# A Mamba-2 block with two layer norms on 8 cores: cached weight loads cut in two, and a PSUM bank given free at its evacuation

## The chip, the cores and the metric

The kernel runs on all 8 cores of one Trainium2 chip. Each core gets one of the 8 sequences of the batch and all weights; nothing is exchanged between cores. The metric is the device time of the slowest core in microseconds.

## The reference

For each sequence of 2048 tokens (width 4096), in the reference's own words cut to what matters:

```python
zxbcdt = hidden_states @ in_proj_w.T          # [2048, 18560]: z 8192, xBC 10240, dt 128
xBC = silu(causal_conv1d(xBC, conv_w, k=4) + conv_b)
# x (128 heads x 64), B, C (8 groups x 128): chunked state-space scan, chunks of 256
y = (Y_diag + Y_off) + D * x
y = y * silu(z)
y = y * rsqrt(mean(y * y) + EPS) * norm_w
attn = hidden_states + y @ out_proj_w.T
x = layernorm(hidden_states + attn)
# 4 experts with rank-16 factors A, B: router, top 2, gates
x = layernorm(x + ffn(x, router_w, A, B))
```

## The kernel before

The tokens go through in 4 blocks of 512 (`tt` 0 to 3). A block has these stages, one after the other on TensorE:

1. Load of the hidden states as bf16 and their transposition to `r1_xt`.
2. Input projection of the conv channels and of dt: 81 tiles of 128 output channels (`f` 64 to 144), each 32 matmuls of 128x128 by 128x512 into one PSUM bank `pm[buf]`, with `buf` alternating between 0 and 1. `acquire_win` (L389) brings a tile's weights into `winT[buf]` (half of `r3_w`). `inproj_ftile` (L421) issues the 32 matmuls; the first of them waits for the weights, the transposed states and the token `t_pm[buf]` of the bank. Then follows a chain on DVE and ACT: cast from PSUM to `r0_xbc` (`t_ev`), Identity with the last conv tap on ACT, three long `scalar_tensor_tensor` steps, three short ones at the edge and one small copy on DVE, and Silu on ACT (`t_si`, L490). All of them go through one buffer, `convtmp`.
3. The state-space scan, 2 chunks of 64 head pairs, in small matmuls; it uses `r3_w` for its own tiles and loads nothing from the weight caches.
4. Input projection of z: 64 tiles of the same kind (`f` 0 to 63, L799), evacuated by one Silu on ACT, with a gating product on DVE and a one-column matmul for the sum of squares. Its first two weight loads wait for the last matmuls of the scan (`t_zwaits`), since they go to `r3_w`.
5. Output projection: 32 tiles (`dmt`, L949), each 64 matmuls into `pm[buf]`, with weights in `woasm[buf]` (half of `r2_big`), brought by `acquire_wout` (L861).
6. Layer norm, router, experts, second layer norm, output.

Block 0 (`pass1`) loads weights as f32, transposes them on TensorE (PSUM banks `pdk`), casts them on DVE, and stores them as bf16 in DRAM, in `win_cache` ([145, 128, 4096]) and `wout_cache` ([32, 128, 8192]). Blocks 1 to 3 load them from there, one DMA for a tile, 1 MB and 2 MB: the `else` branches of the two functions. The load for tile i waits for the matmuls of tile i-2, which used the same buffer.

What sets the order: every engine runs its list in program order (`replay`, L1242). A list entry may wait on semaphores first, and each wait is an instruction of its own in that engine's queue. A wait that an earlier one of the same engine already covers is dropped. Each operation on DVE, ACT and POOL waits for the one before it on its engine. All weight loads and stores stand on SP's queue; the hidden states are loaded by POOL (stage 1) and ACT (stage 6). Each buffer has its own semaphore for loads (`w0`, `w1`, `wo0`, `wo1`), counted up by 16 for each DMA.

Of the kernel before, what the change touches and what calls it, by code (L numbers as in the profile page):

```python
# [61 lines left out]
def build_program():  # L62
# [16 lines left out]
    win_cache = nc.dram_tensor("win_cache", [NF, 128, DM], BF16, kind="Internal").ap()  # L79
    wout_cache = nc.dram_tensor("wout_cache", [NK, 128, DI], BF16, kind="Internal").ap()  # L80
# [6 lines left out]
    with ExitStack() as ctx:  # L87
# [62 lines left out]
        woasm = [r2[:, 0:8192], r2[:, 8192:16384]]  # L150
        x1fm = r2
        x1fmk = x1fm.rearrange("p (k t) -> p k t", t=TT)
        winT = [r3[:, 0:4096], r3[:, 4096:8192]]
# [38 lines left out]
                "xs0", "xs1", "w0", "w1", "cwin0", "cwin1",  # L192
                "img0", "img1", "st0", "st1",
                "wq0", "wq1", "wo0", "wo1", "cwout0", "cwout1",
                "xr", "ob"]
        sems = {n: ctx.enter_context(nc.semaphore(n)) for n in semn}
        blk = ctx.enter_context(nc.Block())

        def dma(queue, stream, out, in_, waits=(), **kw):
            def fn(eng, out=out, in_=in_, kw=kw):  # L200
                return eng.dma_start(out=out, in_=in_, **kw)  # L201
            return P.add(queue, fn, waits=waits, inc=stream, incn=16)
# [20 lines left out]
        def tr(out, in_, waits=(), inc=True):  # L223
            p = in_.shape[0]
            idt = identf if in_.dtype == F32 else identb
            def fn(eng, out=out, in_=in_, p=p, idt=idt):
# [18 lines left out]
                waits=[tk])  # L245
        tk = op("gpsimd", "affine_select", out=e4, in_=e4, compare_op=ALU.is_ge,
                fill=0.0, base=15, pattern=[[-1, 64]], channel_multiplier=16,
                waits=[tk])
# [9 lines left out]
        for ci, cv in enumerate(cvals):  # L258
# [7 lines left out]
                     waits=[t_row1])  # L266
        t_rowd = dma("sync", "rowd", row_d[0:1, 2048:4096], rowbuf[0:1, 0:2048],
                     waits=[t_rowd])
        t_rowd = dma("sync", "rowd", row_d[1:2, 0:2048], rowbuf[0:1, 2048:4096],
                     waits=[t_rowd])  # L270
        t_rowd = dma("sync", "rowd", row_d[1:2, 2048:4096], rowbuf[0:1, 2048:4096],
                     waits=[t_rowd])
# [6 lines left out]
                    waits=[t_al])  # L279
        t_aneg = op("vector", "tensor_scalar_mul", acol, acol, -1.0, waits=[t_aexp])  # L280
        t_dmm = mm(pm[0][:, 0:128], onesf1, rowbuf.bitcast(F32)[0:1, 0:128],
                   waits=[t_drow, tok_setup])
# [68 lines left out]
        for tt in range(min(NT, _NT_LIM)):  # L351
# [6 lines left out]
            for ts in range(4):  # L358
                w = []
# [29 lines left out]
            def acquire_win(f, buf, wprev, extra=()):  # L389
                if pass1:  # L390
                    w = list(extra) + ([wprev] if wprev else [])
                    tn = dma("sync", "w%d" % buf, wnat32[buf],
                             w_in[f * 128:(f + 1) * 128, :], waits=w)
                    evs = []
                    for kg in range(8):
                        tts = []
                        for k4 in range(4):
                            k = kg * 4 + k4
                            w2 = [tn]
                            if len(evs) >= 2 and k4 == 0:  # L400
                                w2.append(evs[-2])
                            tts.append(tr(pdk[kg % 2][:, k4 * 128:(k4 + 1) * 128],
                                          wnat32[buf][:, k * 128:(k + 1) * 128],
                                          waits=w2))
                        evw = list(tts)
                        if kg == 0 and t_cache_win[buf] is not None:
                            evw.append(t_cache_win[buf])
                        evs.append(op(
                            "vector", "tensor_copy",
                            winT[buf].rearrange("p (k c) -> p k c", c=128)[:, kg * 4:(kg + 1) * 4, :],  # L410
                            pdk[kg % 2].rearrange("p (k c) -> p k c", c=128)[:, 0:4, :],
                            waits=evw))
                    t_cache_win[buf] = dma("sync", "cwin%d" % buf, win_cache[f],
                                           winT[buf], waits=[evs[-1]])
                    return evs[-1]
                else:
                    w = list(extra) + ([wprev] if wprev else [])
                    return dma("sync", "w%d" % buf, winT[buf], win_cache[f],
                               waits=w)

            def inproj_ftile(buf, wk, pm_extra):  # L421
                mm_w = [wk, t_xt_done] + pm_extra
                t = None
                for k in range(NK):
                    t = mm(pm[buf][:, 0:TT], winT[buf][:, k * 128:(k + 1) * 128],
                           xtk[:, k, :], waits=mm_w if k == 0 else (),
                           inc=(k == NK - 1), start=(k == 0), stop=(k == NK - 1))
                return t
# [9 lines left out]
            for idx, f in enumerate(range(XBCF0, DTF + 1)):  # L438
                buf = idx % 2
                extra = []  # L440
                if idx <= 1:
                    if tok_r3_free is not None:
                        extra.append(tok_r3_free)
                    if pass1 and tok_r2_free is not None:
                        extra.append(tok_r2_free)
                    if pass1 and tt == 0:
                        extra.append(t_rowd)
                wk = acquire_win(f, buf, t_win_used[buf], extra=extra)
                t_g32 = inproj_ftile(buf, wk, [t_pm[buf]])
                t_win_used[buf] = t_g32  # L450
                if f == DTF:
                    t_dt_evac = op("vector", "tensor_copy", dtt, pm[buf][:, 0:TT],
                                   waits=[t_g32, conv_last])
                    t_pm[buf] = t_dt_evac
                else:
                    j = f - XBCF0
                    xtile = r0j[:, j, :]
                    w_ev = [t_g32]
                    if idx == 0 and tok_r0_free is not None:
                        w_ev.append(tok_r0_free)  # L460
                    t_ev = op("vector", "tensor_copy", xtile, pm[buf][:, 0:TT],
                              waits=w_ev)
                    tl = tailb[:, j * 3: j * 3 + 3]
                    w0 = cw_all[:, j * 4:j * 4 + 1]
                    w1 = cw_all[:, j * 4 + 1:j * 4 + 2]
                    w2c = cw_all[:, j * 4 + 2:j * 4 + 3]
                    w3 = cw_all[:, j * 4 + 3:j * 4 + 4]
                    t_c0 = op("scalar", "activation", out=convtmp, in_=xtile,
                              func=AF.Identity, bias=cb_col[:, j:j + 1], scale=w3,
                              waits=[t_ev, t_cwl])  # L470
                    t_c1 = op("vector", "scalar_tensor_tensor", convtmp[:, 1:TT],
                              xtile[:, 0:TT - 1], w2c, convtmp[:, 1:TT],
                              ALU.mult, ALU.add, waits=[t_c0])
                    t_c2 = op("vector", "scalar_tensor_tensor", convtmp[:, 2:TT],
                              xtile[:, 0:TT - 2], w1, convtmp[:, 2:TT],
                              ALU.mult, ALU.add, waits=[t_c1])
                    t_c3 = op("vector", "scalar_tensor_tensor", convtmp[:, 3:TT],
                              xtile[:, 0:TT - 3], w0, convtmp[:, 3:TT],
                              ALU.mult, ALU.add, waits=[t_c2])
                    t_b0 = op("vector", "scalar_tensor_tensor", convtmp[:, 0:3],  # L480
                              tl, w0, convtmp[:, 0:3], ALU.mult, ALU.add,
                              waits=[t_c3])
                    t_b1 = op("vector", "scalar_tensor_tensor", convtmp[:, 0:2],
                              tl[:, 1:3], w1, convtmp[:, 0:2], ALU.mult, ALU.add,
                              waits=[t_b0])
                    t_b2 = op("vector", "scalar_tensor_tensor", convtmp[:, 0:1],
                              tl[:, 2:3], w2c, convtmp[:, 0:1], ALU.mult, ALU.add,
                              waits=[t_b1])
                    t_tl2 = op("vector", "tensor_copy", tl, xtile[:, TT - 3:TT],
                               waits=[t_b2])  # L490
                    t_si = op("scalar", "activation", out=xtile, in_=convtmp,
                              func=AF.Silu, waits=[t_tl2])
                    t_pm[buf] = t_si
                    conv_last = t_si
            t_wk_last = t_win_used[0]

# [364 lines left out]
            def acquire_wout(dmt, buf, wprev, extra=()):  # L861
# [73 lines left out]
                    return last  # L935
                else:
                    w = list(extra) + ([wprev] if wprev else [])
                    return dma("sync", "wo%d" % buf, woasm[buf], wout_cache[dmt],
                               waits=w)

            t_wo_used = [None, None]
            t_opfm_free = [None, None]
# [6 lines left out]
            for it_o in range(n_dmt + 1):  # L949
              if it_o < n_dmt:  # L950
# [3 lines left out]
                if dmt <= 1:  # L954
                    extra += t_zwaits
                    if pass1:
                        extra.append(t_zmm_last)
                        extra += [t for t in t_cache_win if t is not None]
                wk = acquire_wout(dmt, buf, t_wo_used[buf], extra=extra)
                if _OSUB == "acq":  # L960
                    t_wo_used[buf] = wk
                    t_lnm_done = None
                    continue
                mm_w = [wk, t_gate_last, t_pm[buf]]
                t_mmo = None
                for f in range(NFD):
                    t_mmo = mm(pm[buf][:, 0:TT],
# [311 lines left out]
```

How the kernel before makes its waits and increments, by code:

```python
            def body(eng):  # L1243
                waited = {}
                for (fn, waits, incinfo) in P.steps[name]:
                    for (s, v) in waits:
                        if waited.get(s, 0) < v:
                            eng.wait_ge(sems[s], v)
                            waited[s] = v
                    ins = fn(eng)
                    if incinfo is not None:
                        s, n = incinfo
                        ins.then_inc(sems[s], n)
```

## Time and profile before

| | us |
|---|---|
| runs shown: median of 3 | 12431.63 |
| runs shown: lowest, highest | 12424.7, 12924.56 |
| the profiled execution, its device time | 12429.29 |
| its span on the slowest core (core 6) | 12427.4 |
| spans of the 8 cores | 12397.4 to 12427.4 |
| granted TensorE clock, mean of each core | 0.798 to 0.799 |

The profile is of one execution. Its span runs from the first to the last instruction on core 6, 1.9 us less than the device time. A granted clock of 1.00 is 2.4 GHz, 0.50 is 1.2 GHz, and values between are means over a stretch. In the rows below, L220 is the line in `mm` by which every matmul is issued, L227 that of every transposition, L208 that of every operation of DVE, ACT and POOL, and L201 that of every DMA. So a group is told by its tiles: `pm<-r_xt,r_w` are the matmuls of stages 2 and 4, `pm<-r_xbc,r_big` those of stage 5, and `r_w<-win_cache` and `r_big<-wout_cache` the cached weight loads. PEld is TensorE's weight read, which overlaps its matmuls. "issue" as a releaser means that the engine waited for nothing that the profile shows.

### The profile page before, as it was taken

What the parts mean: (1) busy time and instruction counts of PE and PEld (TensorE: products, weight loads), DVE (VectorE), ACT (ScalarE), POOL (GpSimd) and SP (SyncE); (2) the same over time, 40 slices, a digit from 0 to 9 for tenths busy, and PEclk for the clock granted to TensorE, in tenths of its full rate; (3) what the DMA queues carried; (4) which work ended last, traced back from release to release, by engine and by line L of the source; (5) the groups of instructions that cost most, each with busy time, mean ns of one, the idle gap of its engine ahead of it and who ended that gap; (6) DMA issues with size and microseconds to landing.
All of it is one profiled execution on the core that took longest, in us unless ns stands there. A gap on an engine that the chain in (4) does not pass through costs nothing.

```text
span 12427.4 us, 155243 instructions; the slowest of 8 cores (12397.4 to 12427.4 us)
## 1 busy us (share of the span) xinstructions
PE 9748.6 (78%) x46320; PEld 4726.8 (38%) x46320; DVE 4438.1 (36%) x10608; ACT 2285.0 (18%) x4518; POOL 1660.0 (13%) x2144
## 2 busy tenths in 40 slices
PE   1666667977777777469999992999999659999993
PEld 0333333444444444224444441444444324444441
DVE  1444445533333223345551103555310145551103
ACT  0000002410002223212340002124300112341002
POOL 1000003710000000000470000007400000371000
PEclk9888886578887676679659995995699879759996
DMA  2334341034443333234104442430134334103341
GB/s 40 145 150 153 142 153 66 3 139 167 165 167 149 149 149 146 102 116 152 50 3 139 146 149 75 142 131 3 59 146 149 112 101 152 65 3 122 146 152 72
DMA packets 182220, 1419.97 MB, mean 114 GB/s; under 512 B 45537, under 2 KB 48370, under 8 KB 49014
## 3 DMA queue, kind: packets, MB, share of 16 engines
q1 hardware_dynamic: 154888, 1324.02, 29.4%
q10 hardware_dynamic: 7202, 68.16, 1.4%
q0 software_dynamic: 19312, 17.86, 1.0%
q8 instruction: 393, 6.44, 0.2%
q14 instruction: 425, 3.48, 0.1%
HBM read 1172.78 MB, written 255.06 MB: 115 GB/s over the span
## 4 chain that ended last, share of the span: by engine, by line
PE 53%; POOL 13%; DVE 12%; DMA 10%; issue 7%; ACT 5%; DVEq 1%; POOLq 1%; SPq 0%; ACTq 0%
PE pm L220 44%; PE pd L227 6%; DMA r_big<-L_attn_in_proj_w 6%; POOL r_b L208 5%; POOL zsb L208 5%; DVE r_w L208 4%; POOL r_w L208 3%; DVE r_b L208 2%; DMA r_b<-hs 2%; DVE r_big L208 2%; ACT r_big L208 1%; PE pt L227 1%; ACT r_a L208 1%; DVE r_xt L208 1%; ACT r_xbc L208 1%
## 5 line engine op out<-in xcount | busy, mean ns | idle before, releaser
L220 PE MATMUL pm<-r_xt,r_w 128*128 128x512 bf16 x18560 | 4127.2, 383 | 198.8 <-DVE r_w L208 175.0
L220 PEld LDWEIGHTS pm<-r_xt,r_w 128*128 128x128 bf16 x18560 | 1802.2, 99 | 2439.3 <-issue 405.5
L220 PE MATMUL pm<-r_xbc,r_big 128*128 128x512 bf16 x8192 | 1864.7, 390 | 69.7 <-DVEq L208 69.7
L227 PE MATMUL pd<-identf,r_big 128*128 128x128 f32 x4640 | 915.4, 355 | 754.0 <-DMA r_big<-L_attn_in_proj_w 414.6
L220 PEld LDWEIGHTS pm<-r_xbc,r_big 128*128 128x128 bf16 x8192 | 813.0, 100 | 1077.3 <-issue 183.8
L208 DVE CAST r_w<-pd 128x512 bf16<-128x512 f32 x1160 | 802.5, 692 | 969.4 <-PE pd L227 855.0
L227 PEld LDWEIGHTS pd<-identf,r_big 128*128 128x128 f32 x4640 | 683.5, 182 | 1007.4 <-issue 977.1
L208 POOL TENSOR_TENSOR r_b<-r_b 128x384 bf16<-128x384 bf16 x512 | 464.9, 908 | 3701.2 <-DVE r_w L208 3602.0
L208 DVE SCALAR_TENSOR_TENSOR r_b<-r_xbc,r_a,r_b 128x511 f32<-128x511 bf16 (+2 forms) x960 | 720.0, 750 | 434.8 <-ACT r_b L208 367.5
L208 DVE CAST zsb<-pm 128x512 bf16<-128x512 f32 x132 | 91.3, 692 | 1821.6 <-PE pt L227 1716.4
L201 POOL DMA_DIRECT2D r_b<-hs x16 | 8.7, 544 | 5405.4 <-DMA out<-r_b 5239.0
L227 PE MATMUL pd<-identf,r_w 128*128 128x128 f32 x2048 | 470.9, 391 | 304.7 <-DVE r_big L208 265.2
L220 PE MATMUL pd<-r_big 4*128 4x256 bf16 (+1 forms) x2048 | 701.6, 343 | 0.0
L208 ACT ACTIVATE r_b<-pd 128x384 bf16<-128x384 f32 x1024 | 502.8, 491 | 1036.4 <-PE pd L220 909.1
L208 DVE TENSOR_TENSOR r_w<-pt,r_a 128x128 bf16<-128x128 bf16 x2048 | 598.1, 292 | 235.9 <-PE pt L227 16.1
L208 ACT ACTIVATE r_b<-r_xbc,r_a 128x512 f32<-128x512 bf16 x320 | 260.3, 813 | 1903.8 <-DVE r_xbc L208 1903.5
L208 ACT ACTIVATE zsb<-pm 128x512 bf16<-128x512 f32 x256 | 152.9, 597 | 2418.6 <-PE pm L220 2356.3
L220 PE MATMUL pd<-trimask,identb 128*128 128x128 bf16 x2048 | 585.7, 286 | 0.0
L208 DVE CAST r_xbc<-pm 128x512 bf16<-128x512 f32 x320 | 221.3, 692 | 992.2 <-PE pm L220 992.2
L208 DVE TENSOR_TENSOR r_xbc<-r_xbc,zsb 128x512 bf16<-128x512 bf16 x256 | 109.0, 426 | 1245.3 <-ACT zsb L208 1238.8
L208 ACT ACTIVATE r_big<-pd,nw_col 128x128 bf16<-128x128 f32 x1024 | 376.4, 368 | 687.4 <-PE pd L227 613.2
L208 DVE TENSOR_SCALAR r_big<-pd,nw_col 128x128 bf16<-128x128 f32 x1024 | 359.4, 351 | 393.9 <-PE pd L227 305.7
(142 smaller groups left out, 7216.0 us busy)
## 6 DMA issues: line engine op xcount, KB each, us to landing
r_w<-win_cache SPq DMA_DIRECT2D x435, 1024.0 KB, 4.9
r_big<-L_attn_in_proj_w SPq DMA_DIRECT2D x145, 2048.0 KB, 9.7
r_big<-wout_cache SPq DMA_DIRECT2D x96, 2048.0 KB, 8.0
win_cache<-r_w SPq DMA_DIRECT2D x145, 1024.0 KB, 4.8
r_w<-L_attn_out_proj_w SPq DMA_DIRECT2D x128, 1024.0 KB, 5.7
wout_cache<-r_big SPq DMA_DIRECT2D x32, 2048.0 KB, 7.3
r_b<-hs ACTq DMA_DIRECT2D x16, 2048.0 KB, 8.1
out<-r_b ACTq DMA_DIRECT2D x16, 2048.0 KB, 6.3
```

Of the source, the lines that this page charges most:

```text
L201: return eng.dma_start(out=out, in_=in_, **kw)
L208: return getattr(eng, meth)(*args, **kw)
L220: return eng.matmul(out, lhsT, rhsX, **kw)
L227: return eng.transpose(out, in_, idt[0:p, 0:p])
```

## The change

Three things. In blocks 1 to 3 a tile's weights from `win_cache` are loaded by two DMAs in place of one, each taking half of the columns of all 128 partitions (4 KB of each 8 KB row), on the same queue, with the same waits and with a semaphore each. The tile's first matmul waits for both. The same is done for `wout_cache` (8 KB of each 16 KB row). In stage 2 the bank's token becomes the cast out of PSUM, `t_ev`, in place of the Silu at the end of the conv chain, `t_si`. Buffers, the number of matmuls and the order on every engine stay as they are.

```diff
--- before.py
+++ after.py
@@ -192,6 +192,7 @@
                 "xs0", "xs1", "w0", "w1", "cwin0", "cwin1",
                 "img0", "img1", "st0", "st1",
                 "wq0", "wq1", "wo0", "wo1", "cwout0", "cwout1",
+                "w2", "w3", "wo2", "wo3",
                 "xr", "ob"]
         sems = {n: ctx.enter_context(nc.semaphore(n)) for n in semn}
         blk = ctx.enter_context(nc.Block())
@@ -415,11 +416,16 @@
                     return evs[-1]
                 else:
                     w = list(extra) + ([wprev] if wprev else [])
-                    return dma("sync", "w%d" % buf, winT[buf], win_cache[f],
-                               waits=w)
+                    ta = dma("sync", "w%d" % buf, winT[buf][:, 0:2048],
+                             win_cache[f][:, 0:2048], waits=w)
+                    tb = dma("sync", "w%d" % (buf + 2),
+                             winT[buf][:, 2048:4096],
+                             win_cache[f][:, 2048:4096], waits=w)
+                    return [ta, tb]
 
             def inproj_ftile(buf, wk, pm_extra):
-                mm_w = [wk, t_xt_done] + pm_extra
+                wkl = wk if isinstance(wk, list) else [wk]
+                mm_w = wkl + [t_xt_done] + pm_extra
                 t = None
                 for k in range(NK):
                     t = mm(pm[buf][:, 0:TT], winT[buf][:, k * 128:(k + 1) * 128],
@@ -490,7 +496,7 @@
                                waits=[t_b2])
                     t_si = op("scalar", "activation", out=xtile, in_=convtmp,
                               func=AF.Silu, waits=[t_tl2])
-                    t_pm[buf] = t_si
+                    t_pm[buf] = t_ev
                     conv_last = t_si
             t_wk_last = t_win_used[0]
 
@@ -935,8 +941,12 @@
                     return last
                 else:
                     w = list(extra) + ([wprev] if wprev else [])
-                    return dma("sync", "wo%d" % buf, woasm[buf], wout_cache[dmt],
-                               waits=w)
+                    ta = dma("sync", "wo%d" % buf, woasm[buf][:, 0:4096],
+                             wout_cache[dmt][:, 0:4096], waits=w)
+                    tb = dma("sync", "wo%d" % (buf + 2),
+                             woasm[buf][:, 4096:8192],
+                             wout_cache[dmt][:, 4096:8192], waits=w)
+                    return [ta, tb]
 
             t_wo_used = [None, None]
             t_opfm_free = [None, None]
@@ -957,11 +967,12 @@
                         extra.append(t_zmm_last)
                         extra += [t for t in t_cache_win if t is not None]
                 wk = acquire_wout(dmt, buf, t_wo_used[buf], extra=extra)
+                wkl = wk if isinstance(wk, list) else [wk]
                 if _OSUB == "acq":
-                    t_wo_used[buf] = wk
+                    t_wo_used[buf] = wkl[-1]
                     t_lnm_done = None
                     continue
-                mm_w = [wk, t_gate_last, t_pm[buf]]
+                mm_w = wkl + [t_gate_last, t_pm[buf]]
                 t_mmo = None
                 for f in range(NFD):
                     t_mmo = mm(pm[buf][:, 0:TT],
```

## Rows read from the trace of the kernel before

**Rows 1.** Page, part 1: busy us (share), instructions of each engine.

```profile
PE 9748.6 (78%) x46320; PEld 4726.8 (38%) x46320; DVE 4438.1 (36%) x10608; ACT 2285.0 (18%) x4518; POOL 1660.0 (13%) x2144
```

**Rows 2.** Windows, core 6: us, busy us by engine, TensorE clock, DMA share, GB/s.

```profile
290.00:2012.00 1722.00, 1129.47 (x5189) 649.98 (x5188) 751.81 (x1291) 116.63 (x161) 0.31 (x1) 0.82 0.39 147
5441.00:6006.00 565.00, 563.48 (x2592) 253.34 (x2592) 302.03 (x640) 116.69 (x161) 0.31 (x1) 1.00 0.47 148
6544.00:7021.00 477.00, 471.39 (x2116) 201.25 (x2115) 55.20 (x129) 42.03 (x68) 0.00 (x0) 0.99 0.43 147
7021.00:7475.00 454.00, 452.42 (x2177) 208.24 (x2176) 40.20 (x96) 22.42 (x62) 0.00 (x0) 0.99 0.38 140
```

**Rows 3.** Waits of TensorE over the whole span: us in total, times, longest us.

```profile
PE pm L220 <- DVE r_w L208: 175.0, 145, 1.6
...
PE pm L220 <- DMA r_w<-win_cache: 17.2, 3, 6.2
...
PE pm L220 <- ACT r_xbc L208: 3.2, 3, 1.1
```

**Rows 4.** Timelines, a projection's start: start us, us, engine, what.

```profile
5456.67 1.28 ACT L208 ACT_TABLE_LOAD   x1 [4.01 <-DVE tailb L208]
5457.85 0.69 DVE L208 CAST r_xbc<-pm 128x512 bf16<-128x512 f32 x1 [1.32 <-PE pm L220]
5457.96 0.63 ACT L208 ACTIVATE r_xbc<-r_b 128x512 bf16<-128x512 f32 x1
...
5463.53 0.63 ACT L208 ACTIVATE r_xbc<-r_b 128x512 bf16<-128x512 f32 x1 [4.03 <-DVE tailb L208]
...
5458.73 547.06 PE L220 MATMUL pm<-r_xt,r_w 128*128 128x512 bf16 x2528 [1.06 <-ACT r_xbc L208]
```

**Rows 5.** Timeline, a steady tile: SP's issue; the next weight reads.

```profile
5472.78 0.32 SPq L201 DMA_DIRECT2D r_w<-win_cache  x1
...
5479.31 0.68 PEld L220 LDWEIGHTS pm<-r_xt,r_w 128*128 128x128 bf16 x4 [0.19 <-issue]
```

**Rows 6.** Landing of r_w loads, waits: core 6, 5480:6000; core 4, 10160:10680.

```profile
DMA to landing us min/median/max: 5.2/5.8/6.6
...
DMA to landing us min/median/max: 4.7/5.1/6.9
PE pm L220 <- DMA r_w<-win_cache: 0.5, 2, 0.3
```

**Rows 7.** DMA issues, whole span: count, KB each, median us to landing.

```profile
r_w<-win_cache SPq DMA_DIRECT2D x435, 1024.0 KB, 4.9
...
r_big<-wout_cache SPq DMA_DIRECT2D x96, 2048.0 KB, 8.0
...
r_w<-L_attn_out_proj_w SPq DMA_DIRECT2D x128, 1024.0 KB, 5.7
...
ffn_d<-r_w SPq DMA_DIRECT2D x2, 512.0 KB, 3.4
```

**Rows 8.** DMA queue q1: 7787:8352 (8 KB rows), 9367:9820 (16 KB): packets, MB, share.

```profile
q1 hardware_dynamic: 11392, 82.91, 41.2%
...
q1 hardware_dynamic: 4320, 62.92, 37.1%
```

**Rows 9.** Z projection's start: SP's issues; GB/s in 0.25 us slices from 6540.

```profile
6538.66 0.82 SPq L201 DMA_DIRECT2D r_w<-win_cache  x2
...
GB/s 0 0 262 459 459 328 426 492 393 492 459 295 459 426 459 492 295 459 492 393 328 0 0 0 0 0 0 0 0 0 0 0 0 0 0 0 0 0 0 0
```

**Rows 10.** The chain that ended last: one tile of the output projection.

```profile
7458.99 13.81 PE pm L220 x64
```

**Rows 11.** Output projection's start: SP's first issue, landing, TensorE's matmuls.

```profile
7000.04 1.58 SPq L201 DMA_DIRECT2D r_big<-wout_cache  x1
...
r_big<-wout_cache SPq DMA_DIRECT2D x1, 2048.0 KB, 11.8
...
7021.02 19.25 PE L220 MATMUL pm<-r_xbc,r_big 128*128 128x512 bf16 x75
```

## The prediction

> **What bounds the kernel now.** I read the page's busy times first. TensorE is busy for 78% of the span, no other engine for more than 36% [rows 1]. So the question is which stretches are bound by TensorE and which by a wait that this change touches. The table by stage answers it for token block 1 [rows 2]: in the input projection of the conv channels TensorE is busy 563.48 of 565 us, in the z projection 471.39 of 477, in the output projection 452.42 of 454, all three at a granted clock of 1.00 or 0.99 (2.4 GHz). Blocks 2 and 3 repeat these stages. Block 0 has the low figure, 1129.47 of 1722 us in its first projection, but there the weights are loaded as f32 and transposed, by the branch that the diff leaves alone.
>
> Then the waits of TensorE ahead of a projection matmul [rows 3]. A late load from the weight cache costs 17.2 us in 3 places, and the Silu that today gives a PSUM bank free costs 3.2 us in 3 places. No wait for the cached output weights is listed. The 175.0 us on DVE is in block 0 and stays. What the diff can win is thus 20.4 us of 12,429, or 0.16%.
>
> **Part 1, the bank given free at the evacuation.** Tile 2 of a stage waits for Silu of tile 0. The timeline shows it once: the Silu of tile 0 stands behind a 1.28 us load of the activation table and ends at 5457.96 + 0.63 us, and the matmul that was ready 1.06 us earlier starts at 5458.73 [rows 4]. After it come 2528 matmuls, 79 tiles, in one busy piece of 547.06 us: no later tile waits, since a tile takes 6.92 us and the serial conv chain (cast, Identity, three long and four short DVE steps, Silu) without that table load 6.3 us, from 5457.85 to 5463.53 + 0.63 for tile 1 [rows 4]. With the change the bank is free after the 0.69 us cast, long before. It gives back 1.06 x 3 = 3.2 us. In block 0 TensorE first transposes the next tile's weights, whose copies stand on DVE behind the conv steps; Silu of two tiles ago is long over then, and no such wait is listed there: nothing. Nothing new is queued behind a waiting instruction. The bounds are 0 (should DVE then be the late one) and 3.2; I take -3.2 us.
>
> **Part 2, 435 loads of 1 MB cut in two on SP's queue.** Both halves wait for the same matmul, and the first matmul of the tile waits for both, so nothing can start earlier: the loads only gain or lose as much as the second half lands earlier or later than the whole did.
> The slack comes first. In the steady state the load is issued at 5472.78, and the weights of the tile that needs it are read at 5479.31 [rows 5]: 6.53 us. Landing took 5.2 to 6.6 us, median 5.8, in core 6's first such stage; on core 4 the longest of one stage was 6.9 us, and TensorE waited 0.5 us in 2 places [rows 6]. Over the whole kernel the median is 4.9 us [rows 7]. So the cover is real but thin, 0.7 us for the median load of the slowest stage and 1.6 us elsewhere.
> Now what is added. (a) SP issues 435 more DMAs at 0.32 us each [rows 5]. SP does nothing else in these stages, and the second issue falls within the first half's transfer. (b) Rows of 4 KB in place of 8 KB. The queue's busy share gives the price: with 8 KB rows 41.2% of 565 us over 79 loads is 2.95 us per load on each DMA engine, with 16 KB rows 37.1% of 453 us over 30 loads is 5.60 us [rows 8]. Twice the bytes cost 2.65 us more, so the part that doesn't grow with bytes is 0.29 us per DMA (11392 packets over 79 loads are 144 each, 8 data packets and one small one per engine). With twice as many of both, a split load takes 0.29 us longer. (c) Whether two DMAs on this queue run one behind the other without a hole: at the start of the z projection two loads of 1 MB are issued within 0.82 us, and the queue then moves 262 to 492 GB/s in every quarter microsecond, for 4.75 us on end [rows 9]. There is no hole between them. I take +0.29 us for each load.
> The floor is 0. The ceiling is two DMAs in series. A single 512 KB transfer lands in 3.4 us [rows 7], and that twice is 6.8 us, 1.0 to 1.9 above what the whole load takes, +2.0 us with rounding up. The row nearest to my case is the pair without a hole, so I stay at 0.29. A 1 MB load with 8 KB pieces out of 32 KB rows landed in 5.7 us, amid other traffic [rows 7]; that +0.8 bounds what taking only half of each row could do by itself.
> What it costs: at the three z starts nothing covers the load (17.2 us of waiting in all, [rows 3]), so +0.29 x 3 = +0.9 us. In the steady state a median of 5.8 + 0.29 is still under 6.53; only the tail passes it. I put 1 load in 15 at about 0.15 us, some 28 x 0.15 = +4 us over 429 tiles, an estimate from the medians and longest values of [rows 6].
>
> **Part 3, 96 output weight loads of 2 MB cut in two.** A tile takes 64 matmuls, 13.81 us [rows 10], against 8.0 us to land [rows 7]. Cover 6 us; even the ceiling of +2 us is hidden. The first pair is issued at 7000.04 us and took 11.8 us to land, and is needed at 7021.02 [rows 11]. If that cover of 9 us were gone, it would cost up to 2 us three times. 0 us.
>
> **Part 4, one more semaphore wait ahead of 531 tiles on TensorE's queue.** 79 tiles in 547.06 us are 6.925 us each [rows 4], and 32 matmuls at 13.81 / 64 us are 6.905 [rows 10]: with its present waits a tile's border costs 0.02 us. One wait more costs between 0 and that much, 0 to 11 us. I take 0, as weight reads run ahead of matmuls and the wait can be passed while matmuls are still under way.
>
> **The sum.** -3.2 + 0.9 + 4 + 0 = +1.7 us on the profiled execution's own 12,429.3 us: 12,431 us. That is also the median of the runs shown, 12,431.6, so no further shift is needed: **12,431 us**.
>
> The Trainium skill has a rule that speaks against the change ("DMA: Bandwidth & Descriptors", section "Bandwidth"): gather DMAs to 1 MiB or more for 75% of peak. By the fit in its section on the anatomy of a DMA, 2.0 us and bytes over 436 GB/s, halves paid one behind the other would take 2.0 us longer per load, which is the first rival below; by that rule the sum would be its 12,630 us. The trace bears out a fixed part of about 2 us (2 MB land in 8.0 us, 1 MB in 4.9), but also shows it overlapped by the DMA behind it.
>
> **Rivals.**
> Split loads land late enough to bind (slower). Place: the input and z projections of blocks 1 to 3. For it: the thin slack and core 4's waits. Against it: the pair of loads without a hole. At +2.0 us the stage with median 5.8 waits 5.8 + 2.0 - 6.53 = 1.27 us x 79 = 100 us; the two with 4.9 wait 0.37 x 158 = 58; the z tiles are 7.3 us long (slack 6.9), median about 5, and wait 0.1 x 186 = 19; with tails some 200 us: 12,630 us. Should the stalls take the clock too, as in block 0's first stage, where TensorE is busy 66% and the clock is 0.82 [rows 2], three stages of 565 us grow by 22% at most, to about 13,000. It begins to decide at about +0.7 us per load and reaches 2% (249 us) at 0.6 us of waiting for each of 429 tiles. Chance 0.05, of which 0.03 is over 2%.
> The halves land sooner (faster). Two DMAs might keep the queue fuller. But in the steady state the load is hidden already, and nothing but the three starts could shrink. All of the 17.2 us gone is the most: 12,429.3 - 3.2 - 17.2 = 12,409 us. A gain of a third is likelier: 12,420. Chance 0.12, within 2% in any case.
> The waits on TensorE's queue cost their full 11 us: 12,442 us. Chance 0.13.
> My forecast, with at most some microseconds either way: 0.70.
>
> **How the numbers follow.** All cases but the first rival lie in 12,409 to 12,442. Two of the runs shown lie 7 us apart, and the spans of the cores by 30 us; widened by that the range is 12,400 to 12,480, which leaves out most of the first rival and what no row shows, together under 2 in 10. A comparison of this kernel can tell about 2% from no change. Faster by over 2% would need 249 us, where 20.4 us is all there is: 0.01. Slower by over 2% is the worse part of the first rival: 0.03. Within 2%: 0.96.
>
> **What the changed profile would show.** The wait on ACT r_xbc at the projection matmuls is gone. The wait on the cache loads at the three z starts is still 5 to 6 us each. The landing of a half of 512 KB shows about 3.4 us for the first and about 5 us for the second. TensorE is busy over 99% of each steady projection at a clock of 1.00. SP's queue has some 68,000 more data packets. Wrong would be: many short waits of the projection matmuls on the weight cache loads, a stage of more than 570 us, or a clock below 0.99 in it.

## The result

The changed kernel is slightly faster. The ratio of its time to that of the kernel before is 0.9973, with a 95% interval of 0.996 to 0.9986: some 34 us of 12,430, well inside 2% but outside its own uncertainty. The forecast was +1.7 us, and the most that it could see the change win was 20.4 us.

In many executions of either kernel the cores of one die (cores 0 to 3 or 4 to 7), or of both, are granted a lower clock and take longer, so the medians over all runs (13,009 us after, 12,756 before, 18 runs each) say nothing of the change, and the spans below are means over undisturbed dies, those whose four cores all had a mean granted clock of 0.796 or more, beside such dies of the kernel before on the same chip.

| | mean span of undisturbed dies, us (dies) | kernel before |
|---|---|---|
| changed kernel, over its runs | 12,379 (23) | spans not on record run by run |
| its profiled execution, die 0 | 12,387 | 12,408 and 12,414 in the profile before |

Core 3 of the changed kernel, of the undisturbed die, is read here. Windows of core 3 of the changed kernel, as in [rows 2] (window, us, busy us of PE, PEld, DVE, ACT, POOL, then clock, DMA share and GB/s):

```profile
290.00:2012.00 1722.00, 1139.46 (x5221) 666.60 (x5221) 759.23 (x1308) 120.53 (x167) 0.31 (x1) 0.83 0.41 148
5426.00:5991.00 565.00, 561.72 (x2592) 253.64 (x2590) 303.31 (x642) 118.26 (x163) 0.17 (x1) 1.00 0.45 148
6529.00:7006.00 477.00, 469.96 (x2117) 200.94 (x2115) 55.31 (x130) 42.03 (x68) 0.00 (x0) 0.99 0.42 146
7006.00:7460.00 454.00, 449.26 (x2173) 207.20 (x2171) 40.33 (x96) 23.53 (x64) 0.00 (x0) 1.00 0.38 141
```

Waits of TensorE on the same core (us in total, times, longest us), against [rows 3], and its cached loads (count, KB, median us to landing), against [rows 7]:

```profile
PE pm L221 <- DVE r_w L209: 161.2, 145, 1.5
...
PE pm L221 <- DMA r_w<-win_cache: 20.8, 9, 6.0
```

```profile
r_w<-win_cache SPq DMA_DIRECT2D x870, 512.0 KB, 4.6
...
r_big<-wout_cache SPq DMA_DIRECT2D x192, 1024.0 KB, 7.0
```

In blocks 1 to 3 all is as forecast: the wait on Silu is gone, the three starts of the z projection still wait, 6 short waits on halves have come. The surprise is in the first of the two groups: the wait for the copied weights, which exists in block 0 alone and which the diff doesn't touch, fell from 175.0 to 161.2 us. From 330 to 1990 us, inside block 0's first projection in both kernels, core 3's TensorE gets through 5047 matmuls and transpositions, where it was 4983.

Where the time came from is seen by measuring each stage on TensorE's timeline from its first matmul to that of the next stage. The two ends of block 0's first projection, core 3 of the kernel before and then of the changed one:

```profile
299.10 7.07 PE L220 MATMUL pm<-r_xt,r_w 128*128 128x512 bf16 x32 [1.01 <-DVE r_w L208]
...
2026.30 0.37 PE L227 MATMUL pt<-identf,smallf 128*1 128x128 f32 x1 [11.32 <-ACT smallf L208]
```

```profile
306.00 6.20 PE L221 MATMUL pm<-r_xt,r_w 128*128 128x512 bf16 x28 [1.01 <-DVE r_w L209]
...
2009.50 0.37 PE L228 MATMUL pt<-identf,smallf 128*1 128x128 f32 x1 [11.33 <-ACT smallf L209]
```

That is 1727.2 us against 1703.5. The same for six cores of the kernel before (0 to 4 and 6) and four of the changed one (0 to 3), in us:

| stage | before | changed |
|---|---|---|
| block 0, first projection | 1718.2 to 1727.2 | 1693.4 to 1703.5 |
| block 0, scan | 537.6 to 539.3 | 537.8 to 539.2 |
| block 0, z projection | 1214.8 to 1231.4 | 1209.5 to 1225.3 |
| block 0, output projection and rest | 1649.8 to 1654.4 | 1649.9 to 1655.6 |
| blocks 1 to 3, first projection | 574.6 to 576.4 | 572.9 to 575.3 |
| blocks 1 to 3, z projection | 475.8 to 477.1 | 476.2 to 478.8 |

Block 0's first projection gives 23 us in the mean (1722.4 to 1699.0), and the first projections of blocks 1 to 3 1.6 us each (575.5 to 573.9). The z projections of blocks 1 to 3 take 0.8 us more each (476.4 to 477.2). The stages of block 0 after the first projection are within their spread.

### The profile page after: what moved, and what is told of

Same layout as the page of the kernel before. It is cut to its first block, busy times and chain, and to the rows that moved or that the text cites. A ratio compares the mean times of both kernels' runs of the same rounds, so it can differ in the third digit from the quotient of the medians.

```text
span 13018.1 us, 156226 instructions; the slowest of 8 cores (12378.0 to 13018.1 us)
## 1 busy us (share of the span) xinstructions
PE 10417.6 (80%) x46320; PEld 4885.9 (38%) x46320; DVE 4437.9 (34%) x10608; ACT 2283.2 (18%) x4518; POOL 1660.4 (13%) x2144
## 4 chain that ended last, share of the span: by engine, by line
PE 55%; POOL 13%; DMA 11%; DVE 10%; issue 6%; ACT 4%; DVEq 1%; POOLq 0%; SPq 0%; ACTq 0%
PE pm L221 47%; PE pd L228 6%; DMA r_big<-L_attn_in_proj_w 6%; POOL r_b L209 5%; POOL zsb L209 5%; DVE r_w L209 4%; POOL r_w L209 3%; DVE r_b L209 2%; DMA r_b<-hs 2%; DVE r_big L209 1%; PE pt L228 1%; DMA r_w<-L_attn_out_proj_w 1%; ACT r_big L209 1%; ACT r_a L209 1%; DVE r_xt L209 1%
## 5 line engine op out<-in xcount | busy, mean ns | idle before, releaser
L221 PE MATMUL pm<-r_xt,r_w 128*128 128x512 bf16 x18560 | 4651.7, 418 | 183.2 <-DVE r_w L209 161.6
L221 PEld LDWEIGHTS pm<-r_xt,r_w 128*128 128x128 bf16 x18560 | 1923.9, 105 | 2813.1 <-issue 1983.2
L221 PE MATMUL pm<-r_xbc,r_big 128*128 128x512 bf16 x8192 | 2000.6, 411 | 69.6 <-DVEq L209 69.6
L221 PEld LDWEIGHTS pm<-r_xbc,r_big 128*128 128x128 bf16 x8192 | 845.9, 104 | 1176.5 <-issue 618.3
L228 PEld LDWEIGHTS pd<-identf,r_w 128*128 128x128 f32 x2048 | 338.0, 200 | 434.1 <-issue 422.4
```

Source lines behind the costliest of these rows:

```text
L221: return eng.matmul(out, lhsT, rhsX, **kw)
L228: return eng.transpose(out, in_, idt[0:p, 0:p])
```

## The experiments

Two explanations were set against each other. Theory A: the new bank token saves an instruction. In block 0 the first matmul of a tile waits on DVE's semaphore, for the copied weights, and then on ACT's, for the Silu of two tiles ago. That Silu is long over, but the wait is still an instruction on TensorE's queue, and it stands behind the wait that comes last. The new token is a DVE count lower than that of the weights, so the program drops the wait (a list that has waited for more doesn't wait for less). Theory B: the split loads bring the gain. A third, called rival C in the expectations: what counts is which operation gives the bank free, and a satisfied wait costs nothing. None of the runs below gave a ratio that decides anything (the only one on record, of the second run of the turned order, is 1.010 with an interval of 0.972 to 1.049), so the ratios in the expectations stand unmeasured, and spans and stages decide.

### The two parts apart

```diff
-                    t_pm[buf] = t_si
+                    t_pm[buf] = t_ev
```

> Only the bank token of the input projection is changed (the cast in place of the Silu); all loads stay whole. Theory A, that the gain comes from one satisfied wait fewer on TensorE's queue in block 0: there the cast's token is covered by the wait for the copied weights, so the wait on ACT's semaphore falls away at each of 81 tiles. The stage from the first projection matmul to the scan in block 0 takes 1699 us in place of 1722, as in the changed kernel, blocks 1 to 3 about 2 us less each, and the ratio to the kernel before is 0.9975. Theory B, that the split loads bring the gain: that stage stays at 1722 us and the ratio is above 0.9990.

> The bank token alone once more, since its profile of the first look was taken on a die at a low clock. Theory A (one satisfied wait fewer on TensorE's queue, in block 0): the first projection of block 0 takes 1699 us in place of 1722 and the ratio to the kernel before is 0.9975. Theory B (the split loads bring the gain): 1722 us and a ratio above 0.9990.

The undisturbed dies of the first run spanned 12,375 us (3 dies) against 12,402 (4 dies) of the kernel before on that chip. The second run, on another chip: 12,373 (7) against 12,415 (3), and block 0's first projection took 1699.3, 1694.8, 1696.1 and 1692.7 us on the four cores of the undisturbed die. The bank token alone gives back 27 and 42 us, all of the gain or more.

The loads alone, with the Silu's token:

```diff
-                    return dma("sync", "w%d" % buf, winT[buf], win_cache[f],
-                               waits=w)
+                    ta = dma("sync", "w%d" % buf, winT[buf][:, 0:2048], ...)
+                    tb = dma("sync", "w%d" % (buf + 2), winT[buf][:, 2048:4096], ...)
+                    return [ta, tb]
...
```

> Only the loads of blocks 1 to 3 are cut in two; the bank token stays on the Silu. Theory A: block 0's first projection stays at 1719 to 1727 us, the z projections of blocks 1 to 3 take 0.5 to 1 us more each, and the ratio is 1.000 to 1.001. Theory B: the ratio is 0.998 or less.

Undisturbed dies: 12,406 us (3) against 12,402 (4). The split changes nothing that can be measured, and theory B falls. The profile of this run and that of the first run with the bank token alone have a lower clock (0.73 and 0.74 on the cores below), so the lengths of their stages aren't compared, and the forecast for them stays unchecked. Their idle time ahead of a tile's first matmul in block 0's first projection (window 330 to 1990 us; us in total, times, longest us) can be. Loads split, core 0, then bank token alone, core 0:

```profile
PE pm L221 <- DVE r_w L209: 87.2, 73, 1.6
```

```profile
PE pm L220 <- DVE r_w L208: 80.5, 76, 1.4
```

That is 1.19 us a tile with the Silu's token and 1.06 with the cast's. The run with every load cut in four, further below, also has the Silu's token, and its stage could be read on all eight undisturbed cores: 1720 to 1735 us, as in the kernel before.

### The order of two waits

In block 0's projections alone, the kernel before otherwise:

```diff
-                mm_w = [wk, t_xt_done] + pm_extra
+                mm_w = (pm_extra + [t_xt_done, wk] if pass1
+                        else [wk, t_xt_done] + pm_extra)
```

> The kernel before with its bank token on the Silu as it was; in block 0 alone the first matmul of an input or z projection tile passes the wait on ACT's semaphore ahead of the wait for the copied weights on DVE's, in place of behind it. Theory A (the wait costs time only because it is passed after the last one to come): block 0's first projection falls to about 1700 us though the bank is given free as late as before, and its z projection, 64 tiles of the same form, falls by 64 x 0.15 = 10 to 64 x 0.28 = 18 us; ratio 0.9965 to 0.9975. Rival C (what counts is which operation gives the bank free): no stage changes, ratio 1.000.

> The order of two waits alone, once more: in block 0 the wait on ACT's semaphore is passed ahead of the wait for the copied weights. The first look, at a low clock, showed the idle time in front of a tile's first matmul at 1.05 us against 1.25 in the kernel before. Theory A: block 0's first projection takes about 1700 us, its z projection 10 to 18 us less than 1215; ratio 0.9965 to 0.9975. Rival C (which operation frees the bank is what counts): no stage changes, ratio 1.000.

Here the number of waits is as in the kernel before and the bank is given free as late as before; only which of two waits is passed first differs. Undisturbed dies: 12,376 us (2) against 12,402 (4), and 12,382 (4) against 12,415 (3) in the second run. There block 0's first projection took 1698.8, 1701.4, 1695.6 and 1691.9 us: the whole gain, without giving the bank free any earlier. Block 0's z projection took 1212.3 to 1221.9 us, no more than its spread away from before, so the 10 to 18 us forecast there did not show. The idle time ahead of its first matmuls did fall; from 2620 to 3700 us, kernel before, core 3, then this one, core 7:

```profile
PE pm L220 <- DVE r_w L208: 65.5, 57, 1.5
```

```profile
PE pm L220 <- DVE r_w L208: 60.0, 58, 1.4
```

That is 1.15 and 1.03 us, or 8 us over 64 tiles. This stage differs more than that by itself: it took 1202 to 1231 us on the undisturbed cores of runs that leave its code as it is. The waits inside block 0's first projection, 330 to 1990 us, show both numbers side by side (us in total, times, longest us). Kernel before, core 3, then this one, core 7:

```profile
DVE r_xbc L208 <- PE pm L220: 610.6, 77, 9.8
...
PE pm L220 <- DVE r_w L208: 97.2, 78, 1.7
```

```profile
DVE r_xbc L208 <- PE pm L220: 593.6, 78, 9.1
...
PE pm L220 <- DVE r_w L208: 85.9, 79, 1.5
```

Ahead of a tile's first matmul TensorE is idle 97.2 / 78 = 1.25 us before and 85.9 / 79 = 1.09 with the order turned. DVE's wait from its last weight copy to the cast of the finished tile falls from 7.93 to 7.61 us, that is 0.32 us for each of 81 tiles, 26 us, which covers the 25 that the stage lost.

### More waits, behind and ahead

The changed kernel with three waits more for each tile of that stage, on GpSimd's semaphore for 1, reached at the start of the program (`pads` is 3 for the first matmul of a tile there and 0 elsewhere):

```diff
...
             def fn(eng, out=out, lhsT=lhsT, rhsX=rhsX, kw=kw):
+                for _ in range(pads):
+                    eng.wait_ge(sems["gps"], 1)
                 return eng.matmul(out, lhsT, rhsX, **kw)
...
```

> The changed kernel with three waits more in front of the first matmul of each of block 0's 81 projection tiles, behind the wait for the copied weights. They are on GpSimd's semaphore for the value 1, reached long before, so they hold nothing up. Theory A: each costs what the removed one gave back, 0.15 to 0.28 us a tile, so the stage takes 3 x 12 = 36 to 3 x 23 = 69 us more than the changed kernel's 1699. Rival C: no change, 1699 us.

The stage took 1760.1, 1763.0, 1766.3 and 1763.1 us on the four cores of die 0, where the changed kernel took 1699: 64 us more for 243 waits, 0.26 us each, as theory A expects and rival C does not. Undisturbed dies: 12,433 us (6), against 12,402 (4) of the kernel before on that chip. Its core 0, the same two rows:

```profile
DVE r_xbc L209 <- PE pm L223: 635.6, 76, 9.8
...
PE pm L223 <- DVE r_w L209: 113.8, 76, 1.8
```

1.50 us of idle time ahead of the first matmul, against 1.08 in the changed kernel: 0.14 for each wait. A tile of it, then one of the changed kernel's core 3, from the last copy to the first matmul:

```profile
1031.62 1.49 DVE L209 CAST r_w<-pd 128x512 bf16<-128x512 f32 x2 [0.56 <-PE pd L230]
1033.17 0.32 SPq L202 DMA_DIRECT2D win_cache<-r_w  x1
1033.57 7.07 PE L223 MATMUL pm<-r_xt,r_w 128*128 128x512 bf16 x32 [1.58 <-DVE r_w L209]
```

```profile
1035.44 1.49 DVE L209 CAST r_w<-pd 128x512 bf16<-128x512 f32 x2 [0.16 <-DVE r_w L209]
1037.00 0.32 SPq L202 DMA_DIRECT2D win_cache<-r_w  x1
1037.07 7.07 PE L221 MATMUL pm<-r_xt,r_w 128*128 128x512 bf16 x32 [1.02 <-DVE r_w L209]
```

SP waits for the same copies, so its store marks when the semaphore came. With three waits more the matmul starts 0.40 us after it, in the changed kernel 0.07.

So 0.14 of the 0.26 us are seen ahead of the first matmul. The rest lies in the run of a tile's 32 matmuls. Two tiles of the kernel before, core 3, show it (window, us, busy us of PE, PEld, DVE, ACT, POOL, then clock, DMA share and GB/s):

```profile
405.60:414.30 8.70, 8.68 (x32) 3.41 (x32) 0.00 (x0) 0.00 (x0) 0.00 (x0) 0.81 0.92 279
428.30:435.40 7.10, 7.05 (x32) 3.06 (x32) 0.00 (x0) 0.00 (x0) 0.00 (x0) 1.00 0.94 337
```

Most tiles run at a granted clock of 1.00 (2.4 GHz) and take 7.07 us. In some it starts lower: the matmuls of this one's start come every 0.427 us, those of its end every 0.216, and the run takes 8.69. From 330 to 1990 us such a run of over 8 us has 18 of 77 or 78 tiles in the kernel before (cores 0, 3 and 6), 10 or 11 of 78 or 79 in the changed kernel (cores 0 to 3), and 28 and 30 of 76 with the three waits more (cores 0 and 3). On core 3 the mean run takes 7.47, 7.28 and 7.74 us. So a wait costs once in idle time and once more in the number of tiles in which the clock is lower at the start. The idle time ahead of the first matmul alone doesn't set that number: in the version at the end of the experiments it is as in the changed kernel (1.07 to 1.11 us), and there are 0 to 6 such tiles of 79 on its eight cores, with less idle time elsewhere in a tile. What sets it was not tested.

The same three waits, put ahead of the wait for the weights:

```diff
...
+                if pads:
+                    def pad(eng):
+                        for _ in range(pads):
+                            eng.wait_ge(sems["gps"], 1)
+                    P.steps["tensor"].append((pad, (), None))
...
```

> The changed kernel with the same three long-satisfied waits per tile of block 0's first projection as the run with three more waits, but ahead of the wait for the copied weights, in place of behind it. Theory A (a satisfied wait costs only where it is passed after the last one to come): the stage stays at 1692 to 1703 us and the spans of the cores at full clock near 12,377 us. Rival E (each wait costs its time on the queue wherever it stands): the stage takes 1760 us again and the spans are 12,430.

Undisturbed dies: 12,361 us (2) against 12,403 (6) of the kernel before on that chip: the three waits cost nothing that shows there, and rival E falls. Its profile has a lower clock (0.74 in the stage on core 6), so the length of the stage isn't compared (1788 to 1812 us); but the idle time ahead of the first matmul, core 6, is again 79.8 / 75 = 1.06 us:

```profile
PE pm L221 <- DVE r_w L209: 79.8, 75, 1.4
```

### Own wait first, on every engine

```diff
-            return P.add(engine, fn, waits=tuple(waits) + selfw, inc=sem)
+            return P.add(engine, fn, waits=selfw + tuple(waits), inc=sem)
```

> The kernel before, but every operation of DVE, ACT and POOL waits first for the one before it on its own engine and then for the other engines, in place of the other way round. Nothing else changes, and no wait is left out. Theory A carried over to these engines: where the other engine's semaphore comes last, as in most of block 0's chains and in the scan, one satisfied wait no longer stands behind it. At 0.05 to 0.15 us a crossing and some 12 exposed crossings in a projection tile of block 0, that stage loses 50 to 140 us, and the whole kernel 1 to 3%. Rival C: no change.

> The bank token on the cast, the ACT wait ahead in block 0's projections, and each engine's own wait first; loads whole. Theory A: the gains add up, as they are different waits: that of the own wait plus 23 us in block 0's first projection and 10 to 18 in its z projection, so faster than the kernel with the own wait alone by 0.3%. Rival C: as the kernel before.

The first run is the one that the diff shows; the second adds the bank token on the cast and the turned order of the section above. The first expectation missed, on the side of the sign. No die of either ran at 0.796 or more; those nearest to it, at 0.789 to 0.793, spanned 12,749 us in the mean (4 dies) and 12,729 (5), over 300 above the kernel before. Of the second expectation the comparison between the two came out in its sign, with 20 us or 0.16% in place of 0.3%. The stage that is at the low clock in every kernel (0.50), the scan, can be compared all the same: 577 to 578 us in block 0 and 565 to 567 later in both, where it was 537.6 to 539.3 and 527 to 529. In the scan GpSimd works with one operation behind the other. GpSimd's timeline in it (start us, us), kernel before, core 3, then own wait first, core 2:

```profile
2203.78 0.91 POOL L208 TENSOR_TENSOR zsb<-r_b 128x384 bf16<-128x384 bf16 x1
2204.84 0.67 POOL L208 TENSOR_TENSOR zsb<-r_b,r_xbc 128x256 bf16<-128x256 bf16 x1
2205.65 0.91 POOL L208 TENSOR_TENSOR zsb<-r_b 128x384 bf16<-128x384 bf16 x1
```

```profile
2205.44 0.91 POOL L208 TENSOR_TENSOR zsb<-r_b 128x384 bf16<-128x384 bf16 x1 [0.20 <-ACT r_b L208]
2206.56 0.67 POOL L208 TENSOR_TENSOR zsb<-r_b,r_xbc 128x256 bf16<-128x256 bf16 x1 [0.20 <-POOL zsb L208]
2207.43 0.91 POOL L208 TENSOR_TENSOR zsb<-r_b 128x384 bf16<-128x384 bf16 x1 [0.20 <-POOL zsb L208]
```

This pair takes 1.87 us before and 1.99 with the own wait first, 0.06 for each operation. Over all 512 operations of block 0's scan (4 for each of 64 head pairs and 2 chunks) the mean idle time between two is 0.195 us before and 0.271 after, 39 us in all, which is what this scan takes more. GpSimd's own last result is what comes last there, and turning the order put a satisfied wait (on ACT) behind it.

The same holds for DVE's eight copies of a tile's weights in block 0, which stand one behind the other. Kernel before, core 3, then own wait first, core 0:

```profile
1019.31 0.69 DVE L208 CAST r_w<-pd 128x512 bf16<-128x512 f32 x1 [0.55 <-PE pd L227]
1020.17 1.49 DVE L208 CAST r_w<-pd 128x512 bf16<-128x512 f32 x2 [0.16 <-DVE r_w L208]
```

```profile
1019.60 0.69 DVE L208 CAST r_w<-pd 128x512 bf16<-128x512 f32 x1 [0.38 <-DVE r_w L208]
1020.67 0.69 DVE L208 CAST r_w<-pd 128x512 bf16<-128x512 f32 x1 [0.38 <-DVE r_w L208]
```

A copy that doesn't wait for TensorE starts 0.16 us after the one before it, and with the own wait first 0.38. From the first copy to the last a tile of the first projection takes 7.50 us before and 8.27 after in the mean, one of the z projection 7.2 and 8.3. So the rule is theory A's, and what failed was the expectation's assumption that the other engine comes last in most places. Four scans at 39 us and 145 tiles of block 0 at 0.8 to 1.1 us are some 290 us, most of the over 300; an estimate, as no die was profiled near 0.79, and as it takes every copy to be on the path that paces its stage.

### The split's price, threefold

With the Silu's token, every cached load in four, each part with a semaphore (the loads of `wout_cache` likewise):

```diff
...
+                    return [dma("sync", "w%d" % (buf + 2 * i),
+                                winT[buf][:, i * 1024:(i + 1) * 1024],
+                                win_cache[f][:, i * 1024:(i + 1) * 1024],
+                                waits=w) for i in range(4)]
...
```

> Bank token on the Silu as before; each cached weight load of blocks 1 to 3 is cut in four, with four semaphores, and the first matmul waits for all. It takes the suspected price of the split threefold. By the price of the prediction a load lands 3 x 0.29 = 0.9 us later: the median of the last part to land is near 5.8 us against a slack of 6.5, some loads of each stage pass it, and each input projection of blocks 1 to 3 takes 2 to 10 us more than 575.5; 12,410 to 12,440 us on cores at full clock. If the split costs nothing at all: stages of 575.5 and spans as before. If DMAs are paid one behind the other: 2 us and more for each part, stages above 700 us.

Undisturbed dies: 12,433 us (5) against 12,403 (6). The first projections of blocks 1 to 3 took 577.2 to 585.8 us on the eight cores, 2 to 10 us above 575.5, as expected, and the z projections 475.8 to 479.0. Core 3's waits of TensorE over the whole span, and the landing of its parts in 5480 to 5990 us:

```profile
PE pm L222 <- DMA r_w<-win_cache: 37.3, 29, 7.2
...
DMA to landing us min/median/max: 2.9/4.6/6.8
```

26 short waits beside the three starts: with the tail of the loads the landing passes the cover of 6.5 us. Cut in two, that tail is 6 waits on core 3. The price of a load can be read from the queue's busy share on core 3 from 7820 to 8320 us (packets, MB, share), in the kernel before, the changed one and this one:

```profile
q1 hardware_dynamic: 10415, 75.89, 41.4%
```

```profile
q1 hardware_dynamic: 20798, 75.72, 46.2%
```

```profile
q1 hardware_dynamic: 41286, 75.17, 48.9%
```

Per tile that is 2.9, 3.2 and 3.4 us on each DMA engine: 0.3 us more in two parts, as the prediction worked out, and 0.5 in four (0.8 on core 0), below the 0.9 of the expectation.

### A version that beats both

The bank token on the cast, the order of waits of the section above in block 0, whole loads, and in the conv chain the own wait first for the three operations that wait on another engine last:

```diff
...
+            ws = (selfw + tuple(waits) if own_first
+                  else tuple(waits) + selfw)
...
-                              waits=w_ev)
+                              waits=w_ev, own_first=True)
...
-                              waits=[t_ev, t_cwl])
+                              waits=[t_ev, t_cwl], own_first=True)
...
-                              ALU.mult, ALU.add, waits=[t_c0])
+                              ALU.mult, ALU.add, waits=[t_c0],
+                              own_first=True)
...
```

> An attempt at a version that beats both: whole loads, the bank token on the cast, in block 0's projections the ACT wait ahead of the wait for the weights, and in the conv chain the cast, the Identity and the first long DVE step wait for their own engine first, since there the other engine comes last. Theory A: on top of the bank token's 12,370 us the three crossings give back 81 x 3 x 0.05 to 0.15 = 12 to 36 us in block 0's first projection, and the z projection of block 0 loses up to 10 us: 12,325 to 12,355 us on cores at full clock. If own waits cost nothing there: 12,370.

Undisturbed dies: 12,346 us (5) against 12,403 (6), 57 us less than the kernel before, 0.46%, and beyond the changed kernel. Block 0's first projection took 1659.9 to 1682.1 us on the eight cores, on average 1671.5, 24 less than with the bank token alone. The rows of core 3 in the window of that stage:

```profile
DVE r_xbc L209 <- PE pm L223: 576.6, 78, 9.3
PE pm L223 <- DVE r_w L209: 86.6, 79, 1.4
DVE r_b L209 <- ACT r_b L209: 79.4, 78, 1.3
```

The cast now comes 7.39 us after the last copy in place of 7.61, and the first long DVE step 1.02 us behind the cast in place of 1.15 (89.5 us in 78 times with the bank token alone). These are the crossings whose order was turned.

## Why the prediction was wrong, step by step

- **What bounds the kernel.** The stages and their bounds were read rightly. But "what the diff can win is thus 20.4 us" took the waits listed for the whole of what a diff of waits can touch. The 175.0 us on DVE "is in block 0 and stays": it did not stay.
- **Part 1 is the step that failed.** "Nothing" in block 0 rested on the observation that the Silu of two tiles ago is long over. True, but that shows only that the wait never holds; it is still passed, behind the wait that comes last, on the path that paces the stage (last copy, 32 matmuls, conv chain, next copies). The prediction put this term at 0; it measured 0.29 us a tile, 23 us in all. The text of Part 1 should have asked which instructions disappear when a token moves from ACT's semaphore to DVE's, and [rows 2] said that this stage is the one where TensorE isn't busy, so that queue time there is in the open.
- Part 1 in blocks 1 to 3: -3.2 us was forecast; the three stages lost 1.6 us each in the mean, 5 us. Right in place, and 0.5 us a stage more than the listed wait; by what is not shown.
- **Part 2, the split.** Right. The loads alone changed the span by 4 us of 12,402, inside its spread, and the +0.29 us of a load measured 0.3. One reading was off without harm: the 3.4 us for 512 KB in [rows 7] are those of a store (`ffn_d<-r_w`), not of a load; the shortest halves landed in 3.5 to 3.7 us. The median landing of a part was 4.6 us against 4.9 for the whole (halves are issued one after the other, so this is a mean over first and second), the longest of a stage 6.2 to 8.4 us on die 0, in place of 6.2 to 7.6 on cores 4 and 6 before. The ceiling, two DMAs in series, was rightly left at the edge, and with it the Trainium skill's advice to gather DMAs to 1 MiB ("DMA: Bandwidth & Descriptors", section "Bandwidth"): cutting to 512 KB cost nothing that shows in the time here (TensorE's waits for cached loads went from 17.2 us on core 6 to 20.8 on core 3), and cutting to 256 KB began to. The Trainium skill's page measured that rule, and the fit that the prediction took from it, on DMAs issued from GpSimd; these are issued by SP.
- **Part 3.** Right: no wait on cached output weights is listed.
- **Part 4, the added wait.** "0, as the wait can be passed while matmuls are still under way" held where TensorE is busy: the z projections of blocks 1 to 3 took 0.8 us more in the mean over 64 tiles (477.2 us), and 476.9 with the bank token alone, which adds no wait there. The same thought, turned round, gives the failed step: where TensorE is idle and waiting, a wait behind the last one isn't covered. The price of the wait was bounded at 0.02 us from a stage in which it was hidden; in the open it is 0.14 us in the idle time and 0.26 to 0.29 in the stage.
- **Chances and range.** Within 2% was right. The changed kernel's runs with both dies undisturbed, 12,391 to 12,427 us, lie at the low end of the range, partly outside. None of the cases had a gain by fewer instructions.

What stays open: of the 0.29 us a tile, 0.16 are seen in the idle time ahead of the matmuls, and the rest in fewer tiles that start at a lower clock (18 to 10 or 11 of 78, at 1.6 us each 0.15 us a tile). The counts are the traces'; what decides on a single tile wasn't tested.

## What to carry to other kernels

A wait that never holds anything up isn't free. Where an operation waits on several semaphores, put last the one that comes last, and drop what another wait covers; ask this only of operations that stand on a path where their engine is idle, since behind busy work it cost nothing that showed here. When a diff moves a token from one engine's semaphore to another's, count the wait instructions that appear and vanish in every stage that runs the code, not only in the one it is meant for.

## What the runs showed of the hardware

- A satisfied wait behind the last one to come cost 0.14 us of idle time on TensorE ahead of a matmul (three of them: 0.40 us from SP's store to the matmul, against 0.07), 0.06 to 0.08 us per operation on GpSimd and 0.22 us between two copies on DVE (0.38 against 0.16); ahead of it, three cost nothing that could be measured.
- In block 0's first projection a tile's run of 32 matmuls took 7.07 us at a granted clock of 1.00 and 8.69 us where the clock was lower at its start (0.81 over the run). Such were 18 tiles of 77 or 78 in the kernel before, 10 or 11 in the changed one and 28 to 30 of 76 with three waits more.
- Two DMAs of 512 KB on one queue in place of one of 1 MB cost 0.3 us more of each DMA engine's time and nothing that could be measured in the kernel's; cutting the loads in four (256 KB, and 512 KB for the output weights) cost 30 us over 435 tiles and 96 output tiles.
